# The comparisons of a second sort, moved within the step of an edge loop

## The diff under test

The pieces of the second sort that fall to a step are issued behind the weighting of the step before and ahead of the one-hot rows; they stood at the end of the step, behind the four accumulations. The timetable, the pieces and the work of the other engines stay as they are.

```diff
                     if has(s - 1) and not (first and j == 0):
                         weight(s - 1, j + 3, not has(s))
+                    if isinstance(s, int):
+                        for _ in range(PIECES_AT.get(s, 0)):
+                            next(work)
                     if has(s + 3):
                         onehots(s + 3, j + 3, first and j == 0)
                     if j == 0:
@@
                         clip(s + 1, j + 1)
                     add(2)
                     add(3)
-                    if isinstance(s, int):
-                        for _ in range(PIECES_AT.get(s, 0)):
-                            next(work)
```

## The computation

```python
rows, cols = edge_index                       # src, dst
q = (embeds[rows] @ qTrans).reshape(e, h, hd)
k = (embeds[cols] @ kTrans).reshape(e, h, hd)
v = (embeds[cols] @ vTrans).reshape(e, h, hd)
expAtt = exp(clip(einsum('ehd,ehd->eh', q, k), -10, 10))
attNorm = segment_sum(expAtt, rows, n)[rows]
att = expAtt / (attNorm + 1e-08)
res = segment_sum((att[:, :, None] * v).reshape(e, d), rows, n) + embeds
out = (res - mean) * rsqrt(var + 1e-06) * ln_scale + ln_bias
x = layernorm(x + out)
```

## Where the time went without the edit

| | |
|---|---|
| time, median of 3 runs | 4746.74 us (4741.92 to 4747.37) |
| the profiled execution's own time | 4738.67 us |
| its span | 4736.9 us |
| mean granted clock of PE | 0.79 |
| DVE busy | 3825.2 us (81%) |
| POOL busy | 3262.1 us (69%) |
| PE busy | 2970.8 us (63%) |
| ACT busy | 1765.3 us (37%) |
| bytes moved | 474.51 MB, mean 100 GB/s |

### Its profile

The page is one execution under the profiler, slowest core; times in us unless marked ns, Lnnn a source line. Parts: engine busy times, 40 slices in busy tenths (PEclk is TensorE's granted clock), DMA queues, the critical chain, the costliest instruction groups (busy, mean ns, idle before and its releaser), DMA issues.

```text
span 4736.9 us, 88092 instructions
## 1 busy us (share of the span) xinstructions
PE 2970.8 (63%) x17465; PEld 2570.6 (54%) x17466; DVE 3825.2 (81%) x9566; ACT 1765.3 (37%) x5247; POOL 3262.1 (69%) x3394
## 2 busy tenths in 40 slices
PE   1346666666666666666666666666666666666660
PEld 1224665555565556655565655555655555555550
DVE  9978888888888888888888877777777777777777
ACT  8754555633333333332333222222222222222227
POOL 0012777777777777777777777777777777777767
PEclk8678777887877888778878788788788888887775
DMA  1013333333333333333333333333333333333333
GB/s 37 23 57 107 105 105 106 105 106 106 106 105 105 105 106 106 105 105 105 106 105 105 105 106 105 105 105 105 105 105 105 105 105 105 105 105 105 105 101 103
DMA packets 213434, 474.51 MB, mean 100 GB/s; under 512 B 55610, under 2 KB 106294, under 8 KB 213174
## 3 DMA queue, kind: packets, MB, share of 16 engines
q0 software_dynamic: 159552, 435.90, 32.0%
q1 hardware_dynamic: 53622, 35.58, 2.5%
HBM read 452.01 MB, written 19.25 MB: 99 GB/s over the span
## 4 chain that ended last, share of the span: by engine, by line
POOL 28%; issue 27%; DMA 19%; DVE 18%; PE 2%; DVEq 2%; ACT 2%; POOLq 1%; SPq 0%; ACTq 0%
POOL kv L501 28%; DMA kv<-kv_rows,ring 18%; DVE acc L1078 6%; DVE keys L871 3%; DVE wgt L1070 2%; DVE keys L872 2%; DVE att L1058 1%; DVE att L1063 1%; PE psum L788 1%; PE psum L723 1%; DVEq L343 1%; ACT keys L676 1%; ACT acc L538 1%; PE psum L739 1%; DVEq L1078 1%
## 5 line engine op out<-in xcount | busy, mean ns | idle before, releaser
L501 POOL DMA_INDIRECT kv<-kv_rows,ring x3324 | 3157.9, 950 | 1138.3 <-issue 915.0
L788 PE MATMUL psum<-wgt,onehot 128*128 128x136 f32 x6648 | 1306.6, 354 | 848.1 <-DVE wgt L1070 833.6
L788 PEld LDWEIGHTS psum<-wgt,onehot 128*128 128x128 f32 x6648 | 1105.7, 244 | 1018.9 <-DVE wgt L1070 615.6
L777 PE MATMUL psum<-q_nodes,onehotT 128*128 x6648 | 1247.1, 346 | 460.8 <-DVE prod L1054 447.3
L777 PEld LDWEIGHTS psum<-q_nodes,onehotT 128*128 128x128 f32 x6648 | 1085.0, 248 | 587.2 <-issue 584.9
L619 ACT ACTIVATE psum<-att 128x32 f32<-128x32 f32 x831 | 167.1, 201 | 2751.5 <-DVE att L1063 2748.3
L1054 DVE TENSOR_TENSOR prod<-kv,psum 128x512 f32<-128x512 f32 x831 | 571.2, 687 | 694.7 <-DMA kv<-kv_rows,ring 684.8
L1078 DVE TENSOR_TENSOR acc<-acc,psum 128x136 f32 x3324 | 971.0, 292 | 122.1 <-DVE acc L1078 1.3
L1070 DVE TENSOR_TENSOR wgt<-kv,psum 128x512 f32<-128x512 f32 x831 | 567.2, 683 | 24.1 <-issue 18.0
L1045 DVE TENSOR_TENSOR onehot<-psum,ring 128x512 bf16<-128x512 f32 x831 | 568.2, 684 | 0.4 <-ACT psum L619 0.3
L1058 DVE TENSOR_REDUCE att<-prod 128x32 f32<-128x512 f32 x831 | 564.3, 679 | 0.1
(11 more groups left out here) (112 smaller groups left out, 1300.8 us busy)
## 6 DMA issues: line engine op xcount, KB each, us to landing
kv<-kv_rows,ring POOLq DMA_INDIRECT x3324
kv_rows<-wgt SPq DMA_DIRECT2D x98, 128.0 KB, 1.7
kv<-in_x SPq DMA_DIRECT2D x26, 448.0 KB, 4.0
out<-keys SPq DMA_DIRECT2D x13, 448.0 KB, 3.0
acc<-in_src SPq DMA_DIRECT2D x1, 894.0 KB, 4.8
acc<-in_dst SPq DMA_DIRECT2D x1, 894.0 KB, 6.5
kv<-in_x SPq DMA_DIRECT2D x2, 384.0 KB, 3.6
src_b<-in_src SPq DMA_DIRECT2D x1, 668.5 KB, 7.7
```

The lines of the kernel that those rows point to most:

```text
L501: pool.indirect_dma_start(kv[:, j, t, :], None, kv_dram, bass.IndirectOffsetOnAxis(ap=ring[:, j, R_IDX, t:t + 1], axis=0)).then_inc(gather ...
L777: ins = pe.matmul(bank(2)[:, t * D:(t + 1) * D], onehotT[:, j % 2, t * P:(t + 1) * P], q_nodes[:, bass.ds(at[t], D)], start=True, stop=True)
L788: ins = pe.matmul(seg(j, t), onehot32[:, j % 2, t * P:(t + 1) * P], wgt[:, j % 2, t, :], start=True, stop=True)
```

## Timing with the edit

The kernel needs nearly the same time, 0.4% more.

The changed kernel takes 4761.81 us, median of 7 runs (4755.73 to 4764.88), against 4744.98 us (4732.82 to 4747.37) for the kernel before in the same comparison: a ratio of 1.004, 95% interval 1.003 to 1.005. It is slower by 16.8 us, outside the forecast range of 4738 to 4755 us.

A forecast was written before the change was run, and what follows sets the result against it. The prediction took GpSimd's issue of gathers to bound the edge loop. A gain of 0 x 831 steps, with the 13 us gather excess left unchanged, gave 4746 us, no change that counts, range 4738 to 4755 us.

The forecast's parts named there:

- GpSimd's stream of gathers bounds the loop: Edge loop: GpSimd, issuing the gathers of key and value rows, sets the pace, 1.256 us a gather or 5.03 us a step.
- VectorE has slack: Edge loop beside the second sort: VectorE waits 0.51 us a step for gathered rows in front of the products.
- an earlier weighting gains nothing: Weighting ends up to 0.8 us earlier, but the buffer it frees is not waited for: gain 0 x 831 steps.
- shared by all comparisons wherever they stand: Gathers beside the sort: excess of 952 over 945 ns, 7 ns x 1888, about 13 us, taken as independent of place.
- The way to a slower result that was named: Some 40 chunk arrivals stall VectorE 0.7 us each, GpSimd waits about 28 us, time 4774 us; chance of slower 0.08.

## Looking back

### Why the prediction was wrong

The main cause: the change shifts VectorE's comparisons onto the starts of GpSimd's gathers, and a gather that starts while a comparison with both operands in SBUF runs is held by it and ends later. GpSimd sets the pace of the loop, so the held time goes into the total: its gathers took 3178.5 us instead of 3157.9, 20.6 us more, and the kernel 16.8 us more, where no change was forecast. Gathers that start inside a comparison account for it: what they took over the 0.945 us of an undisturbed gather rose from 11.6 to 31.8 us.

- That GpSimd's stream of gathers bounds the loop, and that VectorE has slack, was right. The kernel before with two comparisons added to each of 352 late steps, at the end of the step, took 4740.58 us against the 4739.04 of the kernel before beside it: about 0.8 us of VectorE work a step cost nothing that can be measured.
- That an earlier weighting gains nothing, since no buffer is waited for, was right too. The idle time in front of a gather is 0.305 us beside the sort before and after, and the weighting that frees its buffer ended at least 2.1 us ahead of it after the change.
- The step that failed: a gather lasts 952 ns beside the sort and 945 behind it, and the prediction put this excess, about 13 us in all, down as "shared by all comparisons wherever they stand" and left it out of what the change costs. It saw the contention in the profile and took its size for independent of the place. It depends on the place: a gather beside the sort takes 965 ns after the change. Products start when gathered rows land (0.27 us past a gather start in the median before, 0.29 after), so VectorE's order has a nearly fixed position against the gather starts, 1.25 us apart. In one step of the kernel before, the comparisons came 2.47 us behind the start of the products (1504.73 to 1507.20), 0.24 us past a gather start, with a microsecond free. In one step of the kernel after, now behind the weighting, they came 3.06 us behind the start of the products (1508.15 to 1511.21), 0.80 us past a gather start and 0.45 us ahead of the next, half of the 0.89 us that these four comparisons take. Between 460 and 2860 us 148 gathers started inside a comparison before, 327 after.
- That the operand and the place make the loss, and not the work: two comparisons put behind the weighting in steps that have no sort took the kernel to 4768.91 us; with one operand read from PSUM, at the same place, it was 4738.95 us. The Trainium skill, "SBUF — State Buffer", section "Who interferes with whom", says that a VectorE instruction with two SBUF inputs contends with a GpSimd instruction that reads SBUF, and one with at most one SBUF input, outside its 2-port performance modes, does not. Both halves agree with these two runs (963 and 945 ns a gather), in which the gathers take their row numbers from SBUF.
- The way to a slower result that was named, comparisons that stall on moved chunks until GpSimd waits for buffers, did not happen: between 450 and 2700 us no wait of VectorE for a moved chunk shows in the kernel after. A slower time was given 8 in 100, and for the wrong reason.
- A repair by reckoning the position failed as well. With the pieces one operation further back, behind the one-hot rows, the comparisons should have begun 0.2 us past a gather start; the kernel took 4756.16 us against 4739.04, with gathers of 961 ns beside the sort. The runs began 0.42 us past a gather start in the median and, at 1.02 us in the median, reached the next; that a late run also shifts the steps behind it, since the products follow directly, is argued and not shown. What stays open is whether another place inside the step would do better than the one before; it was not tried.

### What to carry to other kernels

When one engine's stream of short instructions sets the pace, a rise of its mean duration beside another engine's work (952 against 945 ns here) is a contention to be sized by place: lay the two timelines over each other and ask which instruction runs when the pacing one starts. Slack on the other engine says nothing about it; the order of instructions that are all "off the path" can cost 0.4%. Ahead of moving work, work out where it falls against the pacing engine's starts, and look at which operands it reads.

### What the runs showed of the hardware that was not expected

The hold goes one way for these comparisons. A gather that begins during one is longer by up to 0.38 us in the kernel after between 600 and 2400 us (the longest took 1.33 us against 0.945). The size of the hold can be read off the traces. In 509 gathers of the kernels before and after, of the one with the pieces behind the one-hot rows and of the one with two comparisons behind the weighting, which began at least 0.04 us into a comparison and over 0.15 us ahead of its end, the excess over 0.945 us was what was left of the comparison less 0.11 to 0.15 us, 0.13 in the median. A gather that began within 0.02 us of the comparison's start was not lengthened (70 cases, none by over 0.02 us). But comparisons that begin while a gather already runs keep their 0.28 or 0.29 us (the four that began from 1507.20 to 1507.80 in the kernel before, during the gather from 1506.96 to 1507.90). The Trainium skill, "SBUF — State Buffer", says in the section "SBUF: two separate sides" that whichever starts first has the shared pair for its whole instruction and the other fully blocks; for a comparison behind a gather the trace does not agree.

The clip, a VectorE operation with a single SBUF operand and two constants, does show a hold in that direction. From the timeline of the kernel with two comparisons added behind the weighting of the late steps:

```profile
3549.24 0.95 POOL L501 DMA_INDIRECT kv<-kv_rows,ring  x1 [0.30 <-issue]
...
3549.64 0.18 DVE L1063 TENSOR_SCALAR att<-att 128x32 f32<-128x32 f32 x1
```

and from the kernel after:

```profile
1509.16 0.94 POOL L501 DMA_INDIRECT kv<-kv_rows,ring  x1 [0.30 <-issue]
...
1509.76 0.35 DVE L1063 TENSOR_SCALAR att<-att 128x32 f32<-128x32 f32 x1
```

Starting 0.40 us into a gather the clip took 0.18 us; starting 0.60 us into one it took 0.35 us and ended with it (1510.11 and 1510.10). So a gather keeps the clip out only in its later part; why, no run here shows.
